# An LSTM kernel: order of VectorE's and ScalarE's early work, six steps with h in fp32, pairs from step 24, and i\*g with f\*c in one instruction

### Which function is being tuned?

```python
xz = jnp.einsum('ntd,dk->ntk', x, Wx) + b          # x (32, 128, 512), Wx and Wh (512, 2048)
def step(carry, xz_t):
    prev_h, prev_c = carry
    z = xz_t + prev_h @ Wh
    ai, af, ao, ag = jnp.split(z, 4, axis=1)
    i, f, o, g = sigmoid(ai), sigmoid(af), sigmoid(ao), jnp.tanh(ag)
    next_c = f * prev_c + i * g
    next_h = o * jnp.tanh(next_c)
    return (next_h, next_c), next_h
_, hs = jax.lax.scan(step, (h0, c0), jnp.swapaxes(xz, 0, 1))
return x + jnp.swapaxes(hs, 0, 1)
```

### What does the change do?

h is kept in fp32 for six steps (`N32`), while the input part stays in fp32 for seven (`NX32`); z of step 6 holds an unscaled input part and is multiplied by the common scale (`rescale`). Pairs begin at step 24 (`TS`). The number of input chunks that TensorE has done after a step is a table (`X_DUE`): 12 a step up to step 5, then 10.42. The weights' splits, the seeds and the means are put elsewhere between the cells, the second and third input term change places, and the scales take fewer instructions. The cell multiplies i by g and f by c in one instruction per half. Declarations and context are cut.

```diff
     H2 = G // 2
-    TS = 28
+    TS = 24
     Q0 = TS // C
...
     AHEAD = 5
-    N32 = 7
+    N32 = 6
+    NX32 = 7
     NA = 24
...
     XU = 3 * KC
-    LAG = 8
+    X_DUE = [XU * (t + AHEAD + 1) for t in range(N32)]
+    X_DUE += [X_DUE[-1] + 1042 * (t - N32 + 1) // 100 for t in range(N32, TS - 4)]
+    X_DUE += [X_DUE[-1] + 7, XU * TS]
     OPEN = 13
...
                     elif i < 2 * KC:
-                        product_kc(u, x_hi, w_lo[0], u * XC, i - KC, False)
+                        product_kc(u, x_lo, w_hi[0], u * XC, i - KC, False)
                     else:
-                        product_kc(u, x_lo, w_hi[0], u * XC, i - 2 * KC, False)
+                        if t == NX32:
+                            pe.wait_ge(w_lo_ready[0], NP // KC * (i - 2 * KC + 1))
+                        product_kc(u, x_hi, w_lo[0], u * XC, i - 2 * KC, False)
             def h_part(t, u, k):
...
                         pe.wait_ge(w_lo_ready[1], NP)
+                    if t < NX32:
+                        pe.wait_ge(rescaled, t - N32 + 1)
                     h_part(t, t % U, t // C - Q0 + 1 if t >= TS and t % C == 1 else None)
-                if t + AHEAD < N32:
+                if t + AHEAD < NX32:
                     pe.wait_ge(seeded, t + AHEAD + 1)
-                    product((t + AHEAD) % U, x_all, w32[0], (t + AHEAD) * XC, False)
+                    mm = product((t + AHEAD) % U, x_all, w32[0], (t + AHEAD) * XC, False)
+                    if t + AHEAD >= N32:
+                        mm.then_inc(x_whole, 1)
                 else:
-                    if t + AHEAD == N32:
+                    if t + AHEAD == NX32:
                         pe.wait_ge(w_hi_ready[0], NP)
-                        pe.wait_ge(w_lo_ready[0], NP)
-                    for i in range(XU if t < LAG else XU - 1 if t < TS - 4 else XU // 3):
-                        if done < XU * min(TS, t + AHEAD + 1):
-                            x_part(done // XU, done // XU % U, done % XU, 1)
-                            done += 1
+                    while t < TS - 2 and done < X_DUE[t]:
+                        x_part(done // XU, done // XU % U, done % XU, 1)
+                        done += 1
                 if t == TS - 3:
...
                                      scale=x_scale[r]).then_inc(xs_hi, 1)
+            def wh_half(first, end):
+                for p in range(first, end):
+                    s = slice(p * PIECE, (p + 1) * PIECE)
+                    nc.scalar.activation(w_hi[1][:, s], w32[1][:, s], ACT.Copy,
+                                         scale=w_scale[1]).then_inc(w_hi_ready[1], 1)
+            def rescale(i):
+                act.wait_ge(x_whole, i + 1)
+                u = (N32 + i) % U
+                nc.scalar.activation(z[u][:, :], z[u][:, :], ACT.Copy, scale=s_both[0]).then_inc(rescaled, 1)
             def t_half(i, piece):
...
                 src = wx_block(*((0, 1), (0, 0), (1, 1), (1, 0))[i], piece)
+                act.wait_ge(t_summed, 4 * piece + i + 1)
                 nc.scalar.activation(t_hi[i][:, s].rearrange("p (j c) -> p j c", j=NS), src, ACT.Copy,
...
                 act.wait_ge(o_ready, t + 1)
-                if t == 0:
-                    for n in range(NXA):
-                        x_mean(n)
+                if t == 1:
                     act.wait_ge(wh_magn_ready, KC)
-                if 1 <= t < 5:
-                    if t == 1:
-                        act.wait_ge(w_scale_ready, 2)
-                    for p in range(2 * t - 2, 2 * t):
-                        s = slice(p * PIECE, (p + 1) * PIECE)
-                        nc.scalar.activation(w_hi[1][:, s], w32[1][:, s], ACT.Copy,
-                                             scale=w_scale[1]).then_inc(w_hi_ready[1], 1)
-                if t + U < N32:
+                    act.wait_ge(w_scale_ready, 2)
+                    wh_half(0, 2)
+                    act.wait_ge(scales_ready, 1)
+                    x_half(NX32, 1, 0)
+                elif t >= 2 and t % C == 0 and t + U < TS:
+                    r = 0 if t + U < NA else 1
+                    act.wait_ge(scales_ready, r + 1)
+                    x_half(t + U, C, r)
+                if t + U < NX32:
                     seed(t % U, 1.0)
...
                     seed(t % U, s_both[r])
-                if t == 1:
-                    x_half(N32, 1, 0)
-                elif t >= 2 and t % C == 0 and t + U < TS:
-                    x_half(t + U, C, 0 if t + U < NA else 1)
+                if t == 0:
+                    for n in range(NXA):
+                        x_mean(n)
+                elif t == 2:
+                    wh_half(2, 4)
+                elif t == 3:
+                    wh_half(4, 7)
+                elif t == 4:
+                    wh_half(7, 8)
+                    for i in range(NX32 - N32):
+                        rescale(i)
                 if 5 <= t < 12:
...
                         x_mean(n)
-                if 15 <= t < 23:
-                    i, piece = (t - 15) % 4, (t - 15) // 4
-                    act.wait_ge(t_summed, 8)
-                    t_half(i, piece)
+                if 12 <= t < 20:
+                    t_half((t - 12) % 4, (t - 12) // 4)
                 k = t // C + 2 - Q0
...
                 power(2 + r)
-                link(nc.vector.tensor_scalar(inv_x[r], pow2[:, 2 + r:3 + r], X_ROOM, None, ALU.mult))
-                link(nc.vector.tensor_tensor(s_x[r], inv_x[r], inv_w[0], ALU.mult))
-                link(nc.vector.tensor_scalar(s_h[r], inv_w[1], 2.0 ** -15, None, ALU.mult))
-                link(nc.vector.tensor_tensor(z_unscale[r], s_x[r], s_h[r], ALU.max))
+                link(nc.vector.scalar_tensor_tensor(out=z_unscale[r], in0=pow2[:, 2 + r:3 + r], scalar=x_share,
+                                                    in1=h_share, op0=ALU.mult, op1=ALU.max))
                 link(nc.vector.reciprocal(s_both[r], z_unscale[r]))
-                link(nc.vector.tensor_tensor(x_scale[r], s_both[r], inv_w[0], ALU.mult))
-                link(nc.vector.tensor_tensor(h_scale[r], s_both[r], inv_w[1], ALU.mult))
+                link(nc.vector.tensor_scalar(x_and_h_scale[r], scl[:, 2:4], s_both[r], None, ALU.mult))
                 nc.vector.reciprocal(h_unscale[r], h_scale[r]).then_inc(scales_ready, 1)
...
             def cell(t, plain=False):
-                def forget(k):
+                i_and_f, g_and_c = (v.rearrange("p (a c) -> p a c", a=2) for v in (ifo[:, 0:2 * HS], gc[:, :]))
+                def products(k):
                     dve.wait_ge(if_ready, 2 * t + k + 1)
+                    dve.wait_ge(g_ready, 2 * t + k + 1)
                     s = halves[k]
-                    nc.vector.tensor_tensor(c[:, s], ifo[:, HS + s.start:HS + s.stop], c[:, s],
-                                            ALU.mult).then_inc(fc_ready, 1)
-                def let_in(k):
-                    dve.wait_ge(g_ready, 2 * t + k + 1)
-                    nc.vector.tensor_tensor(ig[:, halves[k]], ifo[:, halves[k]], g[:, halves[k]],
-                                            ALU.mult).then_inc(ig_ready, 1)
+                    nc.vector.tensor_tensor(i_and_f[:, :, s], i_and_f[:, :, s], g_and_c[:, :, s],
+                                            ALU.mult).then_inc(ig_fc_ready, 1)
                 def add(k):
-                    dve.wait_ge(fc_ready, 2 * t + k + 1)
-                    dve.wait_ge(ig_ready, 2 * t + k + 1)
-                    nc.vector.tensor_tensor(c[:, halves[k]], c[:, halves[k]], ig[:, halves[k]],
+                    dve.wait_ge(ig_fc_ready, 2 * t + k + 1)
+                    nc.vector.tensor_tensor(c[:, halves[k]], i_and_f[:, 0, halves[k]], i_and_f[:, 1, halves[k]],
                                             ALU.add).then_inc(c_ready, 1)
...
                     nc.vector.transpose(cT[:, halves[k]], c[:, halves[k]]).then_inc(cT_ready, 1)
-                forget(0)
-                let_in(0)
-                forget(1)
+                products(0)
+                products(1)
                 add(0)
-                let_in(1)
+                add(1)
                 turn(0)
-                add(1)
+                turn(1)
                 if plain:
...
                     dve.wait_ge(os_ready, t - N32 + 2)
-                src = ifo[:, 2 * HS:3 * HS]
-                nc.vector.transpose(oT[:, halves[0]], src[:, halves[0]]).then_inc(oT_ready, 1)
-                turn(1)
-                nc.vector.transpose(oT[:, halves[1]], src[:, halves[1]]).then_inc(oT_ready, 1)
+                for s in halves:
+                    nc.vector.transpose(oT[:, s], ifo[:, 2 * HS + s.start:2 * HS + s.stop]).then_inc(oT_ready, 1)
             def output(t, it, u, unscale):
...
                 nc.vector.tensor_scalar(w_hi[0][:, s], w32[0][:, s], w_scale[0], None, ALU.mult).then_inc(w_hi_ready[0], 1)
-            for p in range(4):
+            for p in range(3):
                 split_lo(0, p)
-            dve.wait_ge(wh_magn_ready, KC)
```

(67 more changed lines are left out.)

### Where does the old version spend its time?

How to read it: one execution, slowest core, us unless ns; L and a number is a source line. 1 busy time by engine, 2 the same in 40 slices (tenths; PEclk the granted TensorE clock), 3 DMA queues, 4 the chain that set the end, 5 groups by cost and what they waited for, 6 DMA issues and landing times.

```text
span 672.0 us, 38500 instructions
## 1 busy us (share of the span) xinstructions
PE 654.9 (97%) x15736; PEld 425.7 (63%) x15736; DVE 521.3 (78%) x2449; ACT 416.0 (62%) x1464; POOL 1.9 (0%) x8
## 2 busy tenths in 40 slices
PE   7989999999999999999999999999999999999994
PEld 2323444444667777776777777777777767777762
DVE  3977787788787878778787878878787877878764
ACT  2575895775666666566666656666665656666552
POOL 0000000000000000000000000000000000000000
PEclk9999999999999999999999999999999999999999
DMA  8970000000000000000000000000000000000000
GB/s 326 414 290 10 18 10 19 18 12 18 20 12 20 16 16 8 16 16 11 12 16 16 8 16 16 15 8 16 16 8 16 16 16 8 16 16 8 18 19 17
DMA packets 13154, 26.20 MB, mean 39 GB/s; under 512 B 1456, under 2 KB 9904, under 8 KB 12080
## 3 DMA queue, kind: packets, MB, share of 16 engines
q1 hardware_dynamic: 13104, 25.50, 10.1%
HBM read 17.10 MB, written 8.39 MB: 38 GB/s over the span
## 4 chain that ended last, share of the span: by engine, by line
PE 87%; DVE 8%; DMA 2%; ACT 2%; issue 1%; SPq 0%; POOL 0%; ACTq 0%; DVEq 0%
PE z L224 53%; PE z L266 33%; DMA wx<-in_wx 2%; DVE wx_lo L589 1%; DVE c L633 1%; DVE wx_hi L769 1%; DVE wh_lo L589 1%; ACT wh_hi L498 1%; DVE ig L627 1%; DVE c L622 1%; ACT ifo L391 0%; DVE wx_magn L762 0%; DVE cT L638 0%; DVE oT L652 0%; ACT z L405 0%
## 5 line engine op out<-in xcount | busy, mean ns | idle before, releaser
L391 ACT ACTIVATE ifo<-z 128x128 f32<-128x128 f32 x256 | 71.8, 281 | 189.3 <-PE z L224 186.9
L266 PE MATMUL z<-wh,wx 128*32 128x256 f16 x4800 | 148.8, 273 | 0.0
L622 DVE TENSOR_TENSOR c<-ifo,c 128x64 f32<-128x64 f32 x256 | 57.6, 225 | 103.8 <-ACT ifo L391 103.4
L266 PEld LDWEIGHTS z<-wh,wx 128*32 128x32 f16 x4800 | 131.1, 97 | 10.7
L224 PE MATMUL z<-wh_hi,hT_hi 128*32 128x512 f16 x1936 | 126.2, 380 | 5.5 <-DVE hT_hi L675 5.5
L224 PE MATMUL z<-wh_lo,hT_hi 128*32 128x512 f16 x1936 | 125.9, 379 | 0.0
L224 PE MATMUL z<-wh_hi,hT_lo 128*32 128x512 f16 x1936 | 125.9, 379 | 0.0
L266 PE MATMUL z<-wx_hi,wx 128*32 128x256 f16 x2400 | 112.1, 273 | 0.0
L402 ACT ACTIVATE tanhcT<-cT 128x64 f32<-128x64 f32 x256 | 65.8, 257 | 39.8 <-DVE cT L638 34.7
L224 PEld LDWEIGHTS z<-wh_hi,hT_lo 128*32 128x32 f16 x1936 | 53.7, 97 | 50.7
L224 PEld LDWEIGHTS z<-wh_lo,hT_hi 128*32 128x32 f16 x1936 | 53.7, 97 | 50.7
(11 more groups left out here) (79 smaller groups left out, 790.4 us busy)
## 6 DMA issues: line engine op xcount, KB each, us to landing
out_y<-y SPq DMA_DIRECT2D x64, 128.0 KB, 1.7
x_all<-in_xT SPq DMA_DIRECT2D x15, 512.0 KB, 15.9
wx<-in_wx SPq DMA_DIRECT2D x4, 1024.0 KB, 11.6
wh<-in_wh SPq DMA_DIRECT2D x4, 1024.0 KB, 18.8
x_all<-in_xT SPq DMA_DIRECT2D x1, 320.0 KB, 3.1
bias_raw<-in_bias SPq DMA_DIRECT2D x1, 256.0 KB, 2.8
x_all<-in_xT SPq DMA_DIRECT2D x1, 192.0 KB, 21.6
hT<-in_h0T SPq DMA_DIRECT2D x1, 64.0 KB, 15.1
```

The costliest lines, as they stand in the source:

```text
L266: mm = pe.matmul(z[u][j * B:(j + 1) * B, part * H2:(part + 1) * H2], a[:, first + i * B:first + (i + 1) * B], b(i, j), start=False, stop=True,
L391: nc.scalar.activation(ifo_if[:, :, s], z_if[:, :, s], ACT.Sigmoid, scale=unscale).then_inc(if_ready, 1)
L622: nc.vector.tensor_tensor(c[:, s], ifo[:, HS + s.start:HS + s.stop], c[:, s], ALU.mult).then_inc(fc_ready, 1)
```

### What were the times without the change?

| what | before |
| --- | --- |
| time, median of 3 runs (lowest to highest) | 671.37 us (671.16 to 671.71) |
| the profiled execution: its own time, and its span | 673.82 us, 672.0 us |
| TensorE matmul busy (PE) | 654.9 us, 97% |
| VectorE busy (DVE) | 521.3 us, 78% |
| ScalarE busy (ACT) | 416.0 us, 62% |
| chain that ended last | PE 87%, DVE 8%, DMA 2%, ACT 2%, issue 1% |
| mean granted TensorE clock | 0.999 |

### Faster or slower?

Slower: a run takes 1.3% more time than it did.

The changed kernel takes 680.53 us (median of 4 runs, 678.39 to 681.71), the kernel before 671.49 us (671.16 to 671.71). The ratio is 1.0131, 95% interval 1.0111 to 1.0150: slower by 9 us.

The account below looks back on a forecast made before the run. The prediction took TensorE, busy 97% of the span, to bound the kernel nearly everywhere. Work removed, early waits, later waits and time given back summed as -2.2 - 3.5 - 1.1 + 1.2 = -5.6 us: 665.8 us, range 663.3 to 669.6.

Parts of the forecast that it names:

- frees VectorE, but not the chain: Cell: joined multiplication starts when g is there, as i*g did; additions and transposes still follow in order; no steady-step change.
- The steady period is TensorE's own work.: Steady steps: the period is TensorE's own work, 2.59 + 2.27 us, so nothing changes there or in the tail.
- this side: Steady steps: joined multiplication delays first half's addition, 0.1 us over slack in some 110 steps, 677 us; slower by over 0.2%: 0.07.
- The early waits, 3.5 us: Up to 75 us: weight splits ahead of the cell hold TensorE back; spreading them by need removes some 3.5 us.
- step 6 in fp16, 0.87 us: Step 6: recurrent product as three fp16 terms, 2.59 us, instead of fp32, 3.46 us; 0.87 us less.
- Two more pairs of steps, 1.3 us: Input part: pairing starts four steps sooner, saving TensorE 4 x 0.32 = 1.3 us.
- the even melt: Between 120 and 180 us: three waits for h, 1.3 us in all; an even melt takes away 1.1 us.
- ScalarE holds up the melt, 1.2 us: While means of x are taken: ScalarE needs 5.18 us in even steps, against 4.84 us asked; 1.2 us given back.

Follow-up runs that it names:

- the instruction in the old order: Changed kernel, joined multiplication kept, but first half's addition directly behind the first product and transposes interleaved as before: 677.55 us, ratio 1.0075.
- four products in the new order: Changed kernel with four multiplications of 64 columns, in the changed cell's order (both halves' products, both additions, then transposes): 672.94 us, ratio 1.0008.

### Why was the prediction wrong?

**The main cause.** i*g and f*c in one instruction make the first half of h ready 0.10 us later after the gates (2.08 us in place of 1.98), and the steady step follows it: 4.96 us in place of 4.88. Of the 0.10 us, 0.02 to 0.03 had been slack. Over the 96 steps from step 31 to step 127 that is 96 x 0.078 = 7.5 of the 9.6 us that this stretch lost in the traces. With the cell of before put back, and all else as changed, the kernel took 670.1 us where before took 672.8 us and the steady step was 4.88 us; with the joined cell alone added to the kernel before it took 682.0 us, steady step 4.96 us.

**The step that failed: "frees VectorE, but not the chain".** The prediction put the joined instruction's effect on the steady steps at nothing. It saw that the joined instruction starts when g is there, as i*g did, and stopped there. Three things came later. The joined instruction started 0.04 us later than i*g had (0.495 in place of 0.452 us), though g is ready at 0.39 us in both. A likely reason, which no run tried alone, is that it stands behind two waits, one for i and f and one for g, where f*c had passed the first of them before g was there. It takes 0.292 us in place of 0.22: f*c used to start at 0.31 us, before g was there, and to end ahead of i*g, and now it is part of the path. And the second product stands ahead of the first addition and waits for the second g, so that the addition starts 0.22 us later. VectorE's queue used to reach h 0.22 us after tanh was over (1.796 against 1.323 + 0.257 us), which hid most of this; 0.06 us of it shows in h's start, and 0.04 us more in the time that h's first half takes. The runs split the 0.10 us: the order alone costs 0.04 us (four products in the new order, 672.9 us), the instruction in the old order 0.08 us (677.6 us); they overlap.

The Trainium skill, page "VectorE: DVE Perf Modes", section "The TRN2 errata — SBUF-src ops pay a fixed extra latency per instruction", gives VectorE one cycle at 0.96 GHz for each further column and a fixed part per instruction: an estimate of 67 ns for 64 columns more. The trace agrees: 292 ns against 225 ns. The same page says, under "Rules for kernel authors", of chained VectorE instructions not to try to fuse them for speed, and to minimize their count. The trace agrees with the second for busy time (19 us less) and not for the path: with fewer instructions the steps became longer.

**"The steady period is TensorE's own work."** It was that, and also the path's, within 0.03 us. The trace of before hints at it in the weight loads' waits between 200 and 600 us:

```profile
PEld z L224 <- DVE hT_hi L675: 11.5, 69, 0.2
```

No wait shows there for the matmuls. A load that waits need not hold up a matmul, so the size of the slack has to be read from starts: the load that takes h started 0.055 us after h was ready, and the first matmul behind it 0.034 us after the load, against 0.002 us after the change. The prediction did price this side (0.1 us over the slack in each of some 110 steps, 677 us), but gave being slower 7 in 100. The mechanism it named, the addition that waits, is the one that came; the slack, called "little", had not been measured, and it was 0.03 us.

**The early waits, 3.5 us, and step 6 in fp16, 0.87 us.** Right by the two traces: step 7 started 5.2 us earlier (69.6 in place of 74.8 us), 0.25 us of which was there at the first recurrent product already. It needs no joined cell: with the old one step 7 starts at 69.1 us. The size is less sure than the direction, since the profiled execution of the kernel before took 673.8 us and the median of its runs was 671.5 us.

**Two more pairs of steps, 1.3 us, and the even melt (input work spread so that TensorE's lead is used up slowly), 1.1 us.** Wrong: between step 7 and step 31 nothing was gained. The prediction took 4.84 us a step from TensorE's work, but a step in which TensorE runs out of work takes 4.93 us with the old cell and 5.03 us with the joined one. The kernel before already showed 4.93 us in such steps (from 165.18 to 170.11 and to 175.04 us). So the matmuls that the early pairs save stand in steps that wait for h. Two traces bear it out: from step 7 to step 31 the kernel before with the joined cell alone took 121.81 us and the whole change 121.80 us, so that pairs and melt brought nothing. With the old cell the stretch was 1.3 us longer than before (121.27 against 119.97 us), and the steady steps lost 0.4 us more. So the change without the joined cell kept 3.9 us of its early 5.7 us, by the spans of the profiled executions (668.1 and 672.0 us). By the medians of the runs it kept 2.6 us (670.1 and 672.8 us), and 1.7 us among the runs with a mean clock of 0.998 or more (669.9 and 671.6 us).

**ScalarE holds up the melt, 1.2 us.** Right in size for the old cell, and wrong for the changed one. With the old cell ScalarE's gates follow its means of x with no idle time shown from step 7 to step 11, and the five steps from 7 to 12 take 25.8 us, 1.1 us more than five of 4.93 us. In the changed kernel they take 25.5 us, 0.3 us more than five of 5.03 us. The joined instruction is not the reason: with four products in the new order h's path asks for 4.97 us, and the five steps take 25.2 us, 0.3 us more than five of those. The prediction took the 5.18 us of a step with the old order. In that order ScalarE sits idle for 0.20 us between the two tanh of a step; in the new order they follow each other directly, and only one step is longer for ScalarE, the one of 5.3 us.

**Not foreseen: the last product at half the clock, 1.6 us.** TensorE starts the last product after 2.26 us of idle time, before and after the change. After, the granted clock fell from 2.4 to 1.2 GHz at 671.4 us, 0.7 us into it, and its last 16 matmuls took 1.72 us in place of 1.04; before, it fell at 670.7 us, when the last product was over. Windows of after around it (start and end, width, then the busy time of TensorE's matmuls, its weight loads, VectorE, ScalarE and GpSimd; the third number from the end is the share of 2.4 GHz that was granted):

```profile
666.00:670.00 4.00, 2.41 (x48) 0.96 (x36) 1.52 (x8) 1.25 (x6) 0.00 (x0) 1.00 0.10 33
670.00:674.00 4.00, 3.33 (x40) 1.43 (x44) 1.51 (x9) 0.40 (x2) 0.00 (x0) 0.67 0.01 4
```

and of before:

```profile
664.00:668.00 4.00, 2.77 (x48) 1.19 (x48) 1.72 (x10) 0.98 (x7) 0.00 (x0) 1.00 0.01 2
668.00:672.00 4.00, 0.00 (x0) 0.00 (x0) 1.78 (x11) 0.65 (x3) 0.00 (x0) 0.84 0.10 33
```

Runs of one kernel differ in this: the mean clock of the 19 runs of before in the experiments was 0.996 to 0.999, and their times 671.2 to 674.7 us. Whether the change makes it more frequent stays open: a clock under 0.998 came in 8 of those 19 runs, in 2 of 10 with the old cell, in 8 of 10 with four products in the new order and in 3 of 4 of the changed kernel. The changed kernel's one run at 0.999 took 678.4 us, still 6.9 us above before's median, so the loss does not hang on the clock.

**What stays open.** At the turn of the loop, once in six steps, the changed kernel takes 5.16 us, the kernel before 4.93 and the joined cell alone 5.03. Some 2 us of the 9.6 lie there. With the four products back in the changed kernel the turn takes 4.93 us in the old order and 4.97 in the new one, so the excess needs the joined instruction; why it is larger in the changed kernel than in the kernel before was not tried.

### What carries over to other kernels?

Joining two instructions saves the engine time and costs the path time, if one of the two used to run while the other's input was still being made; take it where the engine is the limit and leave it where its result is waited for. Before calling a loop bound by TensorE, measure how early its input is there: compare the start of the first weight load that takes it with the start of the matmul behind it. And a step that waits on a chain has a shortest time of its own: work taken out of it beyond that brings nothing, so look for steps of the kernel before in which the engine already ran dry, and read the time from them.

### What did the runs show of the hardware?

One and the same VectorE instruction did not always take the same time. The first half of `hT_hi` (64 columns, fp16) took 0.182 us in the kernels in which the second half followed after 0.27 us, and 0.225 us in those in which it followed after 0.14 us; TensorE's load came by that much later. That is 0.04 us of the 0.10 us of this case. Why was not tried, and it is not simply that the next one follows sooner: with the joined product in the old order the second addition (64 columns, fp32) took 0.182 us though the next instruction followed after 0.10 us, and 0.226 us in the kernel before, where it followed after 0.14 us.

The granted clock of TensorE fell to 1.2 GHz in the tail of every profiled execution, between 662.9 and 671.9 us, after the idle times of the last steps. Whether it caught the last product went with the time from its start to the end: 7.64 us where it did not (before, and the change with the old cell), 9.19 to 9.30 us where it did.
